# Softmax sums by ones over four steps instead of two, eight exponential buffers, later requests for rotation tables and first weights

### What is the reference?

```python
# x: (2, 4096, 2048); 32 query heads and 8 key heads of 64; hidden size 8192
def attn(x):
    q, k, v = rope(heads(x @ wq)), rope(heads(x @ wk)), heads(x @ wv)
    p = softmax(q @ k.T / 8)                    # all 4096 keys
    return merge(p @ v) @ wo
def ffn(x):
    h = relu((x @ sign(up_w).T) * up_scale)
    return (h @ sign(dn_w).T) * dn_scale * output_scale
x = x + layernorm(attn(layernorm(x)))
return x + layernorm(ffn(layernorm(x)))
```

### What does the change do?

Sums by ones are done at every fourth step for four steps, eight matmuls in a row instead of twice four; the ring has eight buffers instead of six, two tiles move to make room, and the counts that others wait for are halved. The table of group j - 1 is requested after the second tile of group j instead of the table of group j. The first V weights are requested when the first tile has landed, the first K weights when the second has.

```diff
-RING = 6
+RING = 8
...
-    pvs = at("pvs", 140, 512, F32)
-    sms = at("sms", 142, 512, F32)
+    pvs = at("pvs", 203.5, 512, F32)
+    sms = at("sms", 205.5, 512, F32)
...
-            if i % 4 == 1:
-                if j >= 2:
-                    e.wait_ge(S["ro"], 2 * (j - 1))
-                e.dma_start(out=tab[j % 2][:], in_=tabs[gr * 128:(gr + 1) * 128, :]
-                            ).then_inc(S["tb%d" % (j % 2)], 16)
+            if i % 4 == 1 and i >= 5:
+                table(e, j - 1)
+        table(e, 7)
...
+    def table(e, j):
+        if j >= 2:
+            e.wait_ge(S["ro"], 2 * (j - 1))
+        e.dma_start(out=tab[j % 2][:], in_=tabs[ORDER[j] * 128:(ORDER[j] + 1) * 128, :]
+                    ).then_inc(S["tb%d" % (j % 2)], 16)
...
         e.dma_start(out=id_bf[:], in_=ident[:]).then_inc(S["c_id"], 16)
+        e.wait_ge(S["xl0"], 16)
         e.dma_start(out=wv_sb[0][:], in_=wv[0:128, :]).then_inc(S["w_v01"], 16)
+        e.wait_ge(S["xl1"], 16)
         e.dma_start(out=wk_sb[0][:], in_=wk[0:128, :]).then_inc(S["w_k01"], 16)
         e.dma_start(out=wk_sb[1][:], in_=wk[128:256, :]).then_inc(S["w_k01"], 16)
...
             t.then_inc(S["pv"], 1)
-            if s == 1 and u >= 1:
+            if s % 4 == 1:
+                return
+            if s == 3 and u >= 1:
                 e.wait_ge(S["smev"], u)
-            for i in range(4):
-                m, h = n - 1 + i % 2, i // 2
-                t = e.matmul(P[32 * i:32 * i + 32, 2560:3072], ones[:, 32 * i:32 * i + 32],
-                             ex[:, (m % RING) * 1024 + h * 512:(m % RING) * 1024 + (h + 1) * 512],
-                             start=(s == 1), stop=(s == 31))
+            for m in (n - 3, n - 1):
+                for i in range(4):
+                    b = ((m + i % 2) % RING) * 1024 + (i // 2) * 512
+                    t = e.matmul(P[32 * i:32 * i + 32, 2560:3072], ones[:, 32 * i:32 * i + 32],
+                                 ex[:, b:b + 512], start=(m % 32 == 0), stop=(m % 32 == 30))
             t.then_inc(S["sm"], 1)
...
             if n >= RING:
-                e.wait_ge(S["sm"], (n - RING) // 2 + 1)
+                e.wait_ge(S["sm"], (n - RING) // 4 + 1)
```

More of the change, by code:

```diff
@@ L253, in sync_prog @@
                     elif tl == 1:
-                        e.wait_ge(S["sm"], 16 * 20)
+                        e.wait_ge(S["sm"], 8 * 20)
                     else:
@@ L296, in dn_load @@
         if k == 0:
-            e.wait_ge(S["sm"], 16 * 32)
+            e.wait_ge(S["sm"], 8 * 32)
             e.wait_ge(S["f0s0"], 16 * 64)
@@ L789, in take @@
             e.tensor_copy(pvs[:], bank(4)).then_inc(S["pvev"], 1)
-            e.wait_ge(S["sm"], 16 * (u + 1))
+            e.wait_ge(S["sm"], 8 * (u + 1))
             e.tensor_copy(sms[:], bank(5)).then_inc(S["smev"], 1)
```

### What did one profiled run look like?

The page is one execution under the profiler, slowest core; times in us unless marked ns, Lnnn a source line. Parts: engine busy times, 40 slices in busy tenths (PEclk is TensorE's granted clock), DMA queues, the critical chain, the costliest instruction groups (busy, mean ns, idle before and its releaser), DMA issues.

```text
span 2478.8 us, 36193 instructions; the slowest of 8 cores (2455.2 to 2478.8 us)
## 1 busy us (share of the span) xinstructions
PE 2218.6 (90%) x13262; PEld 885.4 (36%) x13440; DVE 1043.3 (42%) x1471; ACT 1191.2 (48%) x1265; POOL 121.4 (5%) x191
## 2 busy tenths in 40 slices
PE   3534589999999999998699999999999999999998
PEld 2423333333322222222222222234444444444443
DVE  3423454645556565546635445342360123220013
ACT  5425348888888788787588888850000000000000
POOL 0000000000000011002200000000000000000000
PEclk9866889999999999999799999999999999999999
DMA  8575446667479867685645444554452223342231
GB/s 233 159 178 178 152 88 135 138 159 162 79 180 240 158 122 138 114 144 135 163 97 111 101 99 103 112 128 131 85 187 77 77 102 135 103 153 85 77 111 68
DMA packets 77211, 322.23 MB, mean 130 GB/s; under 512 B 8944, under 2 KB 8944, under 8 KB 65264
## 3 DMA queue, kind: packets, MB, share of 16 engines
q0 software_dynamic: 26352, 120.63, 28.8%
q1 hardware_dynamic: 47232, 174.12, 20.8%
q10 hardware_dynamic: 3456, 25.17, 2.7%
HBM read 359.76 MB, written 65.01 MB: 171 GB/s over the span
## 4 chain that ended last, share of the span: by engine, by line
PE 84%; DMA 7%; DVE 5%; issue 3%; ACT 1%; POOL 0%; SPq 0%; DVEq 0%; ACTq 0%; POOLq 0%
PE P L478 18%; PE P L584 16%; PE P L495 13%; PE P L510 11%; PE P L519 6%; DMA xb<-x 5%; PE P L452 5%; PE P L461 4%; PE P L440 3%; PE P L432 2%; PE P L564 2%; PE P L413 2%; PE P L399 1%; PE P L387 1%; DVE xn L723 1%
## 5 line engine op out<-in xcount | busy, mean ns | idle before, releaser
L647 ACT ACTIVATE ex<-P 128x1024 bf16<-128x1024 f32 x1024 | 1041.4, 1024 | 276.1 <-PE P L495 275.9
L478 PE MATMUL P<-xn2T,upb 128*128 128x512 bf16 x1971 | 461.5, 380 | 11.2 <-ACT ex L647 3.2
L601 ACT ACTIVATE agg<-agg,epsb 128x1 f32<-128x1 f32 x24 | 7.0, 294 | 821.1 <-DVE agg L868 630.9
L510 PE MATMUL P<-ex,VT 128*64 128x512 bf16 x2048 | 322.2, 395 | 6.7 <-DVE pvs L789 6.6
L478 PEld LDWEIGHTS P<-xn2T,upb 128*128 128x128 fp8e4 x2048 | 186.9, 98 | 244.4 <-issue 41.4
L495 PE MATMUL P<-QB,KT 64*128 64x512 bf16 x1024 | 202.6, 393 | 13.7 <-ACT ex L647 11.6
L519 PE MATMUL P<-ex,ones 128*32 128x512 bf16 x2048 | 206.1, 392 | 0.0
L495 PE MATMUL P<-QA,KT 64*128 64x512 bf16 x1024 | 200.3, 388 | 5.1 <-DVE KT L710 3.3
L387 PE MATMUL P<-id_bf,xn 128*128 128x128 bf16 x512 | 42.2, 248 | 180.5 <-DVE xn L723 180.5
L584 PE MATMUL P<-dnb,hid_a 128*128 128x512 fp8e4 x896 | 195.7, 379 | 2.9 <-DVE y L779 1.7
L818 DVE TENSOR_SCALAR f0o<-f0i 128x2048 fp8e4<-128x2048 bf16 x128 | 157.1, 1227 | 22.7 <-DVE f0i L814 22.4
(11 more groups left out here) (110 smaller groups left out, 2045.9 us busy)
## 6 DMA issues: line engine op xcount, KB each, us to landing
xb<-x SPq DMA_DIRECT2D x32, 1024.0 KB, 13.4
f0i<-upw POOLq DMA_DIRECT2D x64, 512.0 KB, 7.6
f0i<-dnw POOLq DMA_DIRECT2D x64, 512.0 KB, 6.2
upb<-scr_up SPq DMA_DIRECT2D x64, 512.0 KB, 4.0
dnb<-scr_dn SPq DMA_DIRECT2D x56, 512.0 KB, 3.6
R<-xnsp SPq DMA_DIRECT2D x10, 2048.0 KB, 10.2
wq<-wq POOLq DMA_DIRECT2D x32, 512.0 KB, 6.9
scr_up<-f0o SPq DMA_DIRECT2D x64, 256.0 KB, 3.6
```

Of the source, the lines that this page charges most:

```text
L478: m = e.matmul(dst, upb[L % 4][:, (b % 2) * 2048 + k * 128:(b % 2) * 2048 + (k + 1) * 128], xn2T[:, k * 512:(k + 1) * 512], start=(k == 0) ...
L510: t = e.matmul(P[64 * h:64 * h + 64, 2048:2560], VT[:, pp * 4096 + kc * 128 + 64 * h:pp * 4096 + kc * 128 + 64 * h + 64], ex[:, (m % RING) ...
L647: e.activation(ex[:, (n % RING) * 1024:(n % RING + 1) * 1024], P[:, (n % 2) * 1024:(n % 2 + 1) * 1024], AF.Exp, bias=-20.0, scale=0.125).t ...
```

### What were the times without the change?

| what | value |
|---|---|
| time, median of 3 | 2480.0 us (2467.77 to 2736.42) |
| profiled execution: time, span of slowest core | 2480.18 us, 2478.8 us |
| busy over the span: PE, DVE, ACT | 90%, 42%, 48% |
| 0 to 60 us: PE busy, DMA rate | 17.99 us, 231 GB/s |
| 60 to 124 us | 38.56 us, 163 GB/s |
| 124 to 186 us | 18.94 us, 178 GB/s |
| 186 to 248 us | 28.03 us, 178 GB/s |
| 248 to 310 us | 31.10 us, 152 GB/s |
| 310 to 620 us | 297.29 us, 136 GB/s |
| 620 to 1240 us: PE busy, ACT busy | 576.24 us, 481.40 us |
| a run of 49 matmuls of 512 columns late in the kernel (L478) | 10.74 us |

### What happened to the run time?

The edit saved 4.4% of the run time.

The kernel takes 2366.14 us (2365.18 to 2368.61) against 2480.00 us (2467.77 to 2482.74) for the kernel before on the same chip: a ratio of 0.9555, 95% interval 0.9515 to 0.9594. That is 114 us less, and 115 us between the two profiled executions (spans of 2478.8 and 2363.8 us); 96 us were forecast, and the time lies in the range given.

A forecast was written before the change was run, and what follows sets the result against it. The prediction took waits for x tiles, with the DMA limiting the return, to bound the first stage and TensorE attention: 2480 - 65 - 31 = 2384 us, predicted as 2385 us, 8 in 10 between 2345 and 2432.

The forecast's parts named there:

- The six stalls, 84 us: First stage, waiting for x tiles: six stalls of 8 to 22 us, one per group, are 84 us that could go.
- The discount for the DMA, 84 down to 65 us: First stage: 55.8 MB at 231 GB/s takes 242 us plus start and end, so the DMA limits the gain to 65 us.
- The sums over four steps, 31 us: Attention on TensorE: eight sums at once drop one change of shape per four steps, 256 x 0.12 = 31 us.
- The first weights behind the first tiles: Start of first stage: the first tile gets its bandwidth earlier, but the first V product waits for weights; no size given.
- The way to no gain: First stage stays at the same DMA rate; doubled sums delay scores, idle ScalarE, stall TensorE: 2470 us; within 2%, chance 0.11.

### Why was the prediction right, and where its sizes were off?

**The main cause.** In the kernel before, SyncE's queue asked for a rotation table between two tile requests, and the table waited until the rotation of an older group had set its buffer free. Six such waits took 125.6 us, and the tiles behind them were requested so late that ScalarE, their first reader (the forecast named VectorE), stood waiting for them: 165.8 us in all, up to 32.0 us at a time. With the tables' requests moved one group later and nothing else, the first score of attention came 87 us earlier (median of the cores) and the kernel took 2388.99 us (median; 2387.23 to 2418.88), against 2480.6 us of the kernel before. With the requests left in place and a third table buffer that takes their wait away, the kernel took 2388.85 us. The two edits differ in where the tables are requested and have in common that this wait goes, and they give the same time; that wait is the cause of some 83 to 92 of the 114 us.

**The six stalls, 84 us: right in size.** The forecast took six stalls of 8 to 22 us from the chain of work that ended last. Their sum is near the 87 us that the tables' edit alone returned. That the two agree so closely may be chance, since the chain of the kernel after still holds tile transfers of 12 to 21 us, now at a nearly full DMA.

**The discount for the DMA, 84 down to 65 us: the step that was off.** The forecast took 231 GB/s, the rate of the first 60 us before, as the most that the DMA would give. For the 55.8 MB that the kernel before moved up to 310 us this gives 242 us, with start and end on top, and so a gain of 65 us. After the change the slowest core had moved 55.3 MB by 213 us, when the statistics of its last tile began: 260 GB/s on average, at DMA shares of 0.91, 0.92 and 0.98 in the stretches up to 186 us. The last tile's statistics came 90 us earlier (303.4 to 213.2 us, medians of the cores), and the 35 us from there to the first score stayed. That the DMA limits the return was right; the rate was too low. The row it was taken from showed a DMA share of only 0.84, and 231 / 0.84 = 275 GB/s would have been nearer. But that quotient is rough: the next two rows before give 163 / 0.52 = 313 and 178 / 0.73 = 244 GB/s. The Trainium skill, "DMA: Bandwidth & Descriptors", section "Measured (HBM→SBUF, 128 partitions, SWDGE, issued from GpSimd)", gives about 358 GB/s for each of two cores of one memory domain that stream together. The means of these stretches, up to 267 GB/s at a share of 0.98, stay well below that figure, though single slices of 5 us in the same trace show up to 382 GB/s; why the means stay below is not shown. For the sum the measured mean decides.

**The sums over four steps, 31 us: mechanism right, size too large.** Attention is 32 units of 32 steps. The forecast gave each run of four steps 0.12 us, the price of one change of matmul shape. Eight changes fewer per unit save 0.92 us in units where every even step has filling work, 8 x 0.115 us, as forecast. The term was wrong in taking this for all 32 units. In 24 of them at least one pair of steps has no filling work, and there the exponential on ScalarE sets the length: TensorE waits 0.47 us for it where four sums used to stand, and the 0.34 us of these sums are not saved. Nine such units that are free of other waits gain 0.58 us each. Taken for all 24, 8 x 0.92 + 24 x 0.58 = 21 us; with the sums alone changed, attention became 18.6 us shorter and the whole kernel 17 us (11 to 23). The Trainium skill, "TensorEngine Tiling (Array Packing)", section "Key Properties", says that a change of tiling mode drains TensorE. The trace agrees in kind: eight sums in a row take 0.55 us from start to next start, two runs of four 0.68 us.

**The first weights behind the first tiles: no gain shown.** The forecast named this edit's two sides and gave it no price of its own. Alone it made the first rotation 4 us earlier and the first score no earlier (346.6 us against 338.6 us before). Beside the tables' edit the first score came at 248.6 us with it and at 251.3 us without it, less than two profiles of an unchanged stage differ (338.6 and 342.3 us).

**The way to no gain did not occur.** It supposed that denser loads would keep the stage where it was and that eight sums in a row would hold up the scores. The DMA rate rose instead, from 163 to 261 GB/s between 60 and 124 us, and in the kernel after units 1 to 7, which have filling work at every even step, show no wait of TensorE.

**What the sum missed, and luck.** The first stage gave 90 us instead of 65, attention 18 instead of 31: two errors that partly cancel, so that the total is nearer than its terms. The medians of the stages add up to 107 us; the time is that of the slowest core, and the first score, spread over 20 us between cores before (328.9 to 348.4 us), is spread over 8 us after. Between the two slowest cores the first stage gave 99 us. Why the spread became smaller was not tested.

### What carries over to other kernels?

A request that waits inside an in-order queue delays everything behind it: look for a queue's wait on an engine's late step in front of requests that another engine needs soon, and give that request a later place or one more buffer. To bound a denser stage, look at the DMA's busy share beside its rate: a rate at a share of 0.84 is not the most that can be had. Rate over share is only a rough estimate of it (275, 313 and 244 GB/s from three rows here, against 260 measured). A saving per repetition holds only where the saved engine sets the length: count the repetitions without filling work apart.

### What was not expected of the hardware?

From 60 us on the granted clock of TensorE in the first stage was higher in the kernel whose TensorE idled less. Between 124 and 186 us it was 0.68 with TensorE busy 18.94 of 62 us before, and 0.83 with 43.41 of 62 us after, a mean of stretches at its two levels, 1.2 and 2.4 GHz. In the first 60 us it was the other way round: 0.98 with 17.99 us busy before, 0.94 with 27.59 us after. Over the whole kernel the cores' means rose from 0.961 to 0.965 before to 0.977 to 0.982 after. How much of the stage's 90 us this returned was not measured apart.

The DMA engines reached a busy share of 0.98 at 267 GB/s. Single tile transfers on the chain stayed at 12 to 21 us in the kernel after although no request stood behind a table any more; a transfer on the chain alone thus does not tell a late request from a full DMA, and the queue's waits and the DMA share do. Requests still waited 184.8 us for free tile buffers; whether more buffers would shorten the stage further was not tried. Why the first score of the kernel with only the weights moved came 8 us later than before (346.6 against 338.6 us) stays open.
